# Column panels in four transfers of 32 partitions instead of one of 128, and the column sums added later

## The chip, the cores and the metric

The kernel runs on the 8 cores of one Trainium2 chip, each core with its own slice of the result and no exchange between them. The time is device microseconds of the slowest core, from one launch; the profile shows one execution of core 0, the slowest of its execution.

## The reference, cut to what matters

A graph layer on N = 8192 nodes with D = 256 features, a residual and a layer norm. All arrays are float32; `adj` has 8192 x 8192 entries (268 MB).

```
deg    = adj.sum(axis=1)
dis    = (deg + 1e-8) ** -0.5
a_norm = dis[:, None] * adj * dis[None, :]
out    = layernorm(x + (a_norm @ x) @ W.T + b)
```

Every row's degree is needed before that row's `x` can be scaled and used, and every core needs the degrees of all rows.

## The kernel before, in words

Core c owns 1024 output rows (8 panels of 128). It needs two things of `adj`. The first is the degree of all 8192 rows; for the 56 panels that it doesn't own ("far" panels) it reads the whole rows, 128 x 8192, which it sums and throws away. The second is its own 1024 rows, laid out transposed on the host as 64 panels of 128 partitions x 1024 "columns"; beside the columns of a panel lies that panel's 128 x 256 piece of `x`. For its 8 own panels these are loaded at the start (`own`); for the 56 far panels they come through `col_ring`.

The rows of a far panel j come in two chunks of 2 MiB (128 partitions x 4096), through `row_ring` with 4 slots. SP issues them (L223); each reuse of a slot waits until ACT (L221) and DVE (L222) have summed what lay in it, half of the chunk each (`sum_chunk`, L309 on ACT, L369 on DVE). DVE adds the partial sums to a degree (L375), Pool raises it to -0.5 (`power`, L252), ACT scales the panel's `x` with it (`scale`, L319, after the first chunk of the next panel), and PE multiplies the panel's columns with it into PSUM (`multiply`, L443). The last panel's rows come in five chunks of falling width.

The columns of four far panels are one group: one transfer of 128 partitions x 20 KB (2560 KB), issued by ACT in `load_cols` (L299) into one of 3 slots. Two groups are loaded ahead; group (j + 7) / 4 is issued after ACT's work on panel j, when j + 7 is divisible by four, and first waits until PE and Pool have used what lay in its slot. `col_landed` tells which semaphore count means that a panel's columns are there. Pool adds each panel's columns to a running sum, `col_sum` (`add_column`, L248), for the degrees of the own rows; `columns_added_by(j)` says how many panels it has added before `power(j)`: j + 6, up to 52, and the last four with panels 47 and 48. PE turns `col_sum` into the own degrees after panel 47 (L471), from where the own panels' products, the projection by `W` and the layer norm follow. The last three panels go straight through `x @ W.T` (L493), so that after the last degree little is left to do.

Queues: SP issues `own`, all rows and the output, ACT the constants and the columns. Both feed the same 16 DMA engines of the core. The order of everything else is written out by hand with semaphores.

Of the kernel before, what the change touches and what calls it, by code (L numbers as in the profile page):

```python
# [30 lines left out]
P = 128  # L31
# [5 lines left out]
FAR = N // P - OWN  # L37
# [11 lines left out]
SLOTS = 4  # L49
LEAD = 8  # L50
TOGETHER = 4
COL_SLOTS = LEAD // TOGETHER + 1
GROUP_COLS = TOGETHER * OWN_ROWS
COLX = OWN_ROWS + D
# [12 lines left out]
def chunks_of(j):  # L67

    widths = LAST_WIDTHS if j == FAR - 1 else (CHUNK,) * CHUNKS
    starts = [sum(widths[:c]) for c in range(len(widths))]  # L70
    return [(j * CHUNKS + c, start // CHUNK, slice(start % CHUNK, start % CHUNK + width))
            for c, (start, width) in enumerate(zip(starts, widths))]


def columns_added_by(j):

    return min(j + 6, FAR - TOGETHER) if j < FAR - LEAD - 1 else min(FAR - TOGETHER + 2 * (j - FAR + LEAD + 2), FAR)


def chunks_until(j):  # L80
# [4 lines left out]
def build_program():  # L85
# [3 lines left out]
    own_colx = nc.dram_tensor("own_colx", [OWN_LOADS, P, OWN // OWN_LOADS, COLX], F32, kind="ExternalInput").ap()  # L89
    far_colx = nc.dram_tensor("far_colx", [FAR // TOGETHER, P, TOGETHER * COLX], F32, kind="ExternalInput").ap()  # L90
    tail_xt = nc.dram_tensor("tail_xt", [P, TAIL, HALVES, P], F32, kind="ExternalInput").ap()
# [5 lines left out]
    with ctx:  # L97
        def sb(name, shape):
            return ctx.enter_context(nc.sbuf_tensor(name, shape, F32))

        def sem(name):
            return ctx.enter_context(nc.semaphore(name))

        row_ring = sb("row_ring", [P, SLOTS, CHUNK])
        col_ring = sb("col_ring", [P, COL_SLOTS, TOGETHER * COLX])
        own = sb("own", [P, OWN, COLX])
# [38 lines left out]
        def h_ps_half(h):  # L145
            return ps[:, h * (OWN_ROWS // BANK):(h + 1) * (OWN_ROWS // BANK), :]

        own_in = [sem(f"own_in{i}") for i in range(OWN_LOADS)]
        rows_in = [sem(f"rows_in{s}") for s in range(SLOTS)]
        cols_in = [sem(f"cols_in{s}") for s in range(COL_SLOTS)]  # L150
        consts_in = sem("consts_in")
# [40 lines left out]
        def col(j):  # L192
            first = j % TOGETHER * OWN_ROWS
            return col_ring[:, j // TOGETHER % COL_SLOTS, first:first + OWN_ROWS]

        def x_of(j):
            first = GROUP_COLS + j % TOGETHER * D
            return col_ring[:, j // TOGETHER % COL_SLOTS, first:first + D]

        def own_x(t):  # L200
            return own[:, t, OWN_ROWS:COLX]

        def rows_landed(n):

            return rows_in[n % SLOTS], 16 * (n // SLOTS + 1)

        def col_landed(j):
            return cols_in[j // TOGETHER % COL_SLOTS], 16 * (j // TOGETHER // COL_SLOTS + 1)

        block = ctx.enter_context(nc.Block())  # L210

# [1 line left out]
        @block.sync  # L213
        def _(sp):
            for i in range(OWN_LOADS):
                per = OWN // OWN_LOADS
                sp.dma_start(own[:, i * per:(i + 1) * per, :], own_colx[i, :, :, :]).then_inc(own_in[i], 16)  # L217
            for j in range(FAR):
                for n, half, columns in chunks_of(j):
                    if n >= SLOTS:  # L220
                        sp.wait_ge(act_summed, n - SLOTS + 1)  # L221
                        sp.wait_ge(dve_summed, n - SLOTS + 1)  # L222
                    sp.dma_start(row_ring[:, n % SLOTS, 0:columns.stop - columns.start], rows[j, :, half * CHUNK + columns.start:half * CHUNK + columns.stop])\  # L223
                        .then_inc(rows_in[n % SLOTS], 16)
            for g, (first, last) in enumerate(BATCHES):
                sp.wait_ge(act_normalised, sum(len(panels) for panels in ACT_NORMS[:g + 1]))
                sp.wait_ge(dve_normalised, g + 1)
                for pair in range(first // PAIR, last // PAIR):
                    sp.dma_start(out[pair, :, :, :], res[:, pair * PAIR:(pair + 1) * PAIR, :]).then_inc(out_stored, 16)
            sp.wait_ge(out_stored, 16 * (OWN // PAIR))  # L230
# [3 lines left out]
        def _(pool):  # L234
# [10 lines left out]
            def add_column(j):  # L245
                pool.wait_ge(*col_landed(j))
                pool.wait_ge(col_sum_done, OWN - 1 + j)
                pool.tensor_tensor(col_sum[:, :], col_sum[:, :], col(j), ALU.add).then_inc(col_sum_done, 1)  # L248
# [17 lines left out]
            for j in range(columns_added_by(-1)):  # L266
                add_column(j)
# [19 lines left out]
        @block.scalar  # L287
        def _(act):
            act.dma_start(wt_sb[:, :, :], w_t).then_inc(consts_in, 16)
            act.dma_start(bias_row[:, :], bias).then_inc(consts_in, 16)  # L290
            act.dma_start(xt_sb[:, :, :, :], tail_xt).then_inc(consts_in, 16)

            def load_cols(g):
                if g >= COL_SLOTS:
                    reused = (g - COL_SLOTS + 1) * TOGETHER
                    act.wait_ge(col_used, reused)
                    act.wait_ge(col_sum_done, OWN - 1 + reused)
                width = GROUP_COLS + D * min(TOGETHER, MAIN - g * TOGETHER)
                act.dma_start(col_ring[:, g % COL_SLOTS, 0:width], far_colx[g, :, 0:width])\  # L299
                    .then_inc(cols_in[g % COL_SLOTS], 16)  # L300

            for g in range(LEAD // TOGETHER):
                load_cols(g)

            def sum_chunk(j, c):
                n, _, columns = chunks_of(j)[c]
                part = row_ring[:, n % SLOTS, 0:(columns.stop - columns.start) // 2]
                act.wait_ge(*rows_landed(n))
                act.activation(part, part, ACT.Copy, accum_out=sums[:, j, 1 + 2 * c:2 + 2 * c])\  # L309
                    .then_inc(act_summed, 1)  # L310

            def scale(j):
                scaled = x_of(j) if j < MAIN else tail_y[:, j - MAIN, :]
                act.wait_ge(dis_done, j + 1)
                if j < MAIN:
                    act.wait_ge(*col_landed(j))
                else:
                    act.wait_ge(xw_read, 1)
                act.activation(scaled, scaled, ACT.Copy, scale=dis[:, OWN + j:OWN + j + 1]).then_inc(x_scaled, 1)  # L319

            def scale_own():
                act.wait_ge(own_dis_done, 1)
                act.wait_ge(residual_done, 1)
                for t in range(OWN):
                    act.activation(own_x(t), own_x(t), ACT.Copy, scale=dis[:, t:t + 1]).then_inc(own_x_scaled, 1)

            for j in range(FAR):
                for c in range(len(chunks_of(j))):
                    sum_chunk(j, c)
                    if c == 0 and j > 0:  # L330
                        scale(j - 1)
                    if c == 0 and j == OWN_AT:
                        scale_own()
                    if j == H_AT and c == CHUNKS - 1:
                        act.wait_ge(h_done, H_BANKS)
                        act.activation(h_t[:, 0, :].rearrange("p (i n) -> p i n", n=BANK), h_ps_half(0), ACT.Copy).then_inc(h_read[0], 1)
                if (j + 7) % TOGETHER == 0 and LEAD <= j + 7 < FAR:
                    load_cols((j + 7) // TOGETHER)
            for i, t in enumerate(SQUARED_BY_ACT):
                act.wait_ge(out_sum_done, t + 1)  # L340
                act.activation(squares[:, i, :], out_ps[t], ACT.Square, scale=1.0 / math.sqrt(D),  # L341
                               accum_out=mean_var[:, t, 1:2]).then_inc(squared, 1)
            for g, panels in enumerate(ACT_NORMS):
                act.wait_ge(rstd_done, g + 1)
                for t in panels:
                    act.activation(res[:, t, :], out_ps[t], ACT.Copy, scale=rstd[:, t:t + 1])\  # L346
                        .then_inc(act_normalised, 1)
# [3 lines left out]
        def _(dve):  # L351
# [13 lines left out]
            def sum_chunk(j, c):  # L365
                n, _, columns = chunks_of(j)[c]
                width = columns.stop - columns.start
                dve.wait_ge(*rows_landed(n))  # L368
                dve.tensor_reduce(sums[:, j, 2 + 2 * c:3 + 2 * c], row_ring[:, n % SLOTS, width // 2:width],  # L369
                                  AX_X, ALU.add).then_inc(dve_summed, 1)  # L370
# [160 lines left out]
```

## Time and profile before

| | |
|---|---|
| time, median of 3 runs | 827.25 us (826.27 to 827.73) |
| the profiled execution's own time | 826.95 us |
| its span (core 0, first to last instruction) | 825.4 us |
| spans of the 8 cores | 823.4 to 825.4 us |
| busy: PE / DVE / ACT / POOL | 44% / 34% / 31% / 23% |
| bytes moved, mean rate over the span | 278.35 MB, 337 GB/s |
| row queue (q1) / column queue (q10), share of the 16 DMA engines' span | 84.9% / 13.0% |

The 1.55 us between span and time lie around the program. A compute engine's busy share is an average over the span; the DMA engines' two shares add up to 97.9%.

### The profile page before, as it was taken

What the parts mean: (1) busy time and instruction counts of PE and PEld (TensorE: products, weight loads), DVE (VectorE), ACT (ScalarE), POOL (GpSimd) and SP (SyncE); (2) the same over time, 40 slices, a digit from 0 to 9 for tenths busy, and PEclk for the clock granted to TensorE, in tenths of its full rate; (3) what the DMA queues carried; (4) which work ended last, traced back from release to release, by engine and by line L of the source; (5) the groups of instructions that cost most, each with busy time, mean ns of one, the idle gap of its engine ahead of it and who ended that gap; (6) DMA issues with size and microseconds to landing.
All of it is one profiled execution on the core that took longest, in us unless ns stands there. A gap on an engine that the chain in (4) does not pass through costs nothing.

```text
span 825.4 us, 3054 instructions; the slowest of 8 cores (823.4 to 825.4 us)
## 1 busy us (share of the span) xinstructions
PE 364.4 (44%) x614; PEld 156.8 (19%) x614; DVE 281.4 (34%) x196; ACT 256.2 (31%) x307; POOL 193.7 (23%) x137
## 2 busy tenths in 40 slices
PE   0205252433544342635334444435352345369875
PEld 0202121211111111212111111112121112134354
DVE  0243432333333324323323233243243232343354
ACT  0122332332333323323323233233243232353344
POOL 0893211121211212111212121122112121340001
PEclk9857567575756777665767666657577676669998
DMA  8999999999999999999999999999999999999993
GB/s 271 340 343 344 343 341 344 343 347 344 339 348 344 347 345 347 345 347 343 348 343 351 344 349 347 337 345 347 345 349 343 351 343 347 334 350 346 347 337 119
DMA packets 19750, 278.35 MB, mean 337 GB/s; under 512 B 2193, under 2 KB 2322, under 8 KB 3346
## 3 DMA queue, kind: packets, MB, share of 16 engines
q1 hardware_dynamic: 17424, 241.18, 84.9%
q10 hardware_dynamic: 2306, 36.96, 13.0%
q14 instruction: 15, 0.12, 0.1%
q8 instruction: 5, 0.08, 0.0%
HBM read 277.09 MB, written 1.05 MB: 337 GB/s over the span
## 4 chain that ended last, share of the span: by engine, by line
DMA 89%; DVE 8%; issue 1%; PE 1%; ACT 0%; SPq 0%; POOLq 0%; DVEq 0%; ACTq 0%
DMA row_ring<-rows 89%; DVE sums L369 8%; PE ps L493 1%; DVE res_mean L387 0%; DVE res_mean L389 0%; DVE stats L405 0%; SPq L217 0%; POOLq L97 0%; DVEq L368 0%; ACT row_ring L309 0%; ACT squares L341 0%; ACT res L346 0%; SPq L222 0%; SPq L223 0%; ACT tail_y L319 0%
## 5 line engine op out<-in xcount | busy, mean ns | idle before, releaser
L443 PE MATMUL ps<-col_ring 128*128 128x512 f32 x424 | 306.6, 891 | 423.4 <-ACT col_ring L319 423.4
L369 DVE TENSOR_REDUCE sums<-row_ring 128x1 f32<-128x2048 f32 (+2 forms) x115 | 256.4, 2230 | 498.5 <-DMA row_ring<-rows 498.4
L309 ACT ACTIVATE row_ring<-row_ring 128x2048 f32<-128x2048 f32 (+2 forms) x115 | 214.5, 1865 | 521.5 <-DMA row_ring<-rows 521.4
L443 PEld LDWEIGHTS ps<-col_ring 128*128 128x128 f32 x424 | 119.3, 296 | 609.2 <-issue 609.2
L252 POOL TENSOR_TENSOR dis<-deg,minus_half 128x1 f32<-128x1 f32 x56 | 32.7, 584 | 596.4 <-DVE deg L375 596.4
L248 POOL TENSOR_TENSOR col_sum<-col_sum,col_ring 128x1024 f32<-128x1024 f32 x56 | 131.0, 2338 | 1.0
L443 PE MATMUL ps<-own 128*128 128x512 f32 x64 | 27.6, 592 | 0.0
L319 ACT ACTIVATE col_ring<-col_ring,dis 128x256 f32<-128x256 f32 x53 | 26.1, 493 | 2.1 <-POOL dis L252 2.1
L309 ACT ACTIVATION_READ_ACCUMULATOR row_ring<-row_ring 128x1 f32 x115 | 21.4, 186 | 0.0
L453 PE MATMUL ps<-wt_sb,xt_sb 128*128 128x256 f32 x12 | 5.3, 631 | 26.8 <-DVE wt_sb L358 26.8
L443 PEld LDWEIGHTS ps<-own 128*128 128x128 f32 x64 | 12.2, 190 | 15.3 <-issue 15.3
L261 POOL TENSOR_TENSOR col_sum<-col_sum,own 128x1024 f32<-128x1024 f32 x6 | 14.6, 2432 | 0.9
L493 PE MATMUL ps<-tail_y,col_ring 128*128 128x256 f32 x48 | 12.4, 421 | 2.4 <-ACT tail_y L319 2.4
L309 ACT ACT_TABLE_LOAD x1 | 1.3, 1283 | 36.8 <-DMA row_ring<-rows 36.8
L493 PEld LDWEIGHTS ps<-tail_y,col_ring 128*128 128x128 f32 x48 | 10.2, 216 | 4.4 <-issue 2.8
L375 DVE TENSOR_REDUCE deg<-sums 128x1 f32<-128x5 f32 (+1 forms) x56 | 8.8, 158 | 5.9 <-ACT row_ring L309 0.3
L453 PEld LDWEIGHTS ps<-wt_sb,xt_sb 128*128 128x128 f32 x12 | 3.9, 332 | 27.7 <-issue 26.8
L354 DVE TENSOR_REDUCE wt_mean<-wt_sb 128x2 f32<-128x512 f32 x1 | 0.7, 685 | 24.0 <-DMA xt_sb<-tail_xt 24.0
L481 PE MATMUL ps<-wt_sb,h_t 128*128 128x256 f32 x32 | 7.1, 381 | 1.9 <-DVE h_t L383 1.9
L257 POOL TENSOR_TENSOR col_sum<-own 128x1024 f32<-128x1024 f32 x1 | 2.3, 2342 | 21.4 <-DMA own<-own_colx 21.4
L481 PEld LDWEIGHTS ps<-wt_sb,h_t 128*128 128x128 f32 x32 | 6.0, 190 | 3.5 <-issue 2.7
L264 POOL TENSOR_TENSOR res<-own,bias_sb 128x2048 f32<-128x2048 f32 x1 | 4.5, 4482 | 0.0
(41 smaller groups left out, 47.7 us busy)
## 6 DMA issues: line engine op xcount, KB each, us to landing
row_ring<-rows SPq DMA_DIRECT2D x111, 2048.0 KB, 24.6
col_ring<-far_colx ACTq DMA_DIRECT2D x13, 2560.0 KB, 18.8
own<-own_colx SPq DMA_DIRECT2D x2, 2560.0 KB, 17.1
col_ring<-far_colx ACTq DMA_DIRECT2D x1, 2176.0 KB, 17.1
row_ring<-rows SPq DMA_DIRECT2D x1, 1024.0 KB, 17.8
out<-res SPq DMA_DIRECT2D x4, 256.0 KB, 2.6
row_ring<-rows SPq DMA_DIRECT2D x1, 512.0 KB, 12.6
xt_sb<-tail_xt ACTq DMA_DIRECT2D x1, 384.0 KB
```

Of the source, the lines that this page charges most:

```text
L248: pool.tensor_tensor(col_sum[:, :], col_sum[:, :], col(j), ALU.add).then_inc(col_sum_done, 1)
L252: pool.tensor_tensor(dis[:, OWN + j:OWN + j + 1], deg[:, OWN + j:OWN + j + 1], minus_half[:, 0:1], ALU.pow).then_inc(dis_done, 1)
L261: pool.tensor_tensor(col_sum[:, :], col_sum[:, :], own[:, t, 0:OWN_ROWS], ALU.add)\
L264: pool.tensor_tensor(res[:, :, :], own[:, :, OWN_ROWS:COLX], bias_sb[:, None, :].to_broadcast([P, OWN, D]), ALU.add).then_inc(residual_don ...
L309: act.activation(part, part, ACT.Copy, accum_out=sums[:, j, 1 + 2 * c:2 + 2 * c])\
L319: act.activation(scaled, scaled, ACT.Copy, scale=dis[:, OWN + j:OWN + j + 1]).then_inc(x_scaled, 1)
L369: dve.tensor_reduce(sums[:, j, 2 + 2 * c:3 + 2 * c], row_ring[:, n % SLOTS, width // 2:width], AX_X, ALU.add).then_inc(dve_summed, 1)
L375: dve.tensor_reduce(deg[:, OWN + j:OWN + j + 1], sums[:, j, 0:1 + 2 * len(chunks_of(j))], AX_X, ALU.add).then_inc(deg_done, 1)
L443: ins = pe.matmul(h_ps(h, i), x[:, h * P:(h + 1) * P], columns[:, i * BANK:(i + 1) * BANK], start=first, stop=last)
L453: ins = pe.matmul(xw_ps[:, k, :], xt_sb[:, k, h, :], wt_sb[:, h, :], start=h == 0, stop=h == HALVES - 1)
L481: pe.matmul(out_ps[t], h_t[:, h, t * P:(t + 1) * P], wt_sb[:, h, :], start=h == 0, stop=False)
L493: ins = pe.matmul(out_ps[t], col(MAIN + k)[:, t * P:(t + 1) * P], tail_y[:, k, :], start=False, stop=k == TAIL - 1)
```

## The change

A group's 2560 KB come as four transfers of 640 KB, each the 20 KB rows of 32 partitions (`quarter`), on the same queue. Quarter q of group (j + 8) / 4 is issued after ACT's work on panel j with q = (j + 8) mod 4, so that one goes out per panel, the first a panel earlier and the last two panels later than the whole group was issued. The two groups at the start and the last group (after panel 45, as before) are issued as four quarters in a row. A group's semaphore counts to 64 in place of 16. Because a group is complete only with its last quarter, Pool adds three panels later: `columns_added_by` is j + 3 in place of j + 6, so that five columns instead of two are added ahead of `power(47)`.

```diff
+QUARTER = P // TOGETHER
 def columns_added_by(j):
-    return min(j + 6, FAR - TOGETHER) if j < FAR - LEAD - 1 else min(FAR - TOGETHER + 2 * (j - FAR + LEAD + 2), FAR)
+    return min(j + 3, FAR - TOGETHER) if j < FAR - LEAD - 1 else min(FAR - TOGETHER + 2 * (j - FAR + LEAD + 2), FAR)
...
         def col_landed(j):
-            return cols_in[j // TOGETHER % COL_SLOTS], 16 * (j // TOGETHER // COL_SLOTS + 1)
+            return cols_in[j // TOGETHER % COL_SLOTS], 16 * TOGETHER * (j // TOGETHER // COL_SLOTS + 1)
...
-            def load_cols(g):
+            def load_cols(g, quarter):
...
-                act.dma_start(col_ring[:, g % COL_SLOTS, 0:width], far_colx[g, :, 0:width])\
-                    .then_inc(cols_in[g % COL_SLOTS], 16)
+                first = quarter * QUARTER
+                act.dma_start(col_ring[first:first + QUARTER, g % COL_SLOTS, 0:width],
+                              far_colx[g, first:first + QUARTER, 0:width]).then_inc(cols_in[g % COL_SLOTS], 16)
             for g in range(LEAD // TOGETHER):
-                load_cols(g)
+                for quarter in range(TOGETHER):
+                    load_cols(g, quarter)
...
-                if (j + 7) % TOGETHER == 0 and LEAD <= j + 7 < FAR:
-                    load_cols((j + 7) // TOGETHER)
+                if LEAD <= j + 8 < FAR - TOGETHER:
+                    load_cols((j + 8) // TOGETHER, (j + 8) % TOGETHER)
+                if j + 7 == FAR - TOGETHER:
+                    for quarter in range(TOGETHER):
+                        load_cols(FAR // TOGETHER - 1, quarter)
```

## Rows read from the trace of the kernel before

**Rows 1.** The chain that ended last: shares, and its last transfer.
```profile
DMA 89%; DVE 8%; issue 1%; PE 1%; ACT 0%; SPq 0%; POOLq 0%; DVEq 0%; ACTq 0%
...
786.46 21.03 DMA row_ring<-rows
```

**Rows 2.** DMA over the span: share and rate in 40 slices, queues.
```profile
DMA  8999999999999999999999999999999999999993
GB/s 271 340 343 344 343 341 344 343 347 344 339 348 344 347 345 347 345 347 343 348 343 351 344 349 347 337 345 347 345 349 343 351 343 347 334 350 346 347 337 119
DMA packets 19750, 278.35 MB, mean 337 GB/s; under 512 B 2193, under 2 KB 2322, under 8 KB 3346
...
q1 hardware_dynamic: 17424, 241.18, 84.9%
q10 hardware_dynamic: 2306, 36.96, 13.0%
```

**Rows 3.** Transfers by line: count, size, median us from issue to landing.
```profile
row_ring<-rows SPq DMA_DIRECT2D x111, 2048.0 KB, 24.6
col_ring<-far_colx ACTq DMA_DIRECT2D x13, 2560.0 KB, 18.8
...
row_ring<-rows SPq DMA_DIRECT2D x1, 128.0 KB, 2.5
```

**Rows 4.** ACT in order of time: chunk sums and column issues (start us, us).
```profile
346.92 1.91 ACT L309 ACTIVATE row_ring<-row_ring 128x2048 f32<-128x2048 f32 x1 [3.84 <-DMA row_ring<-rows]
347.07 0.33 ACTq L299 DMA_DIRECT2D col_ring<-far_colx  x1
...
355.23 1.91 ACT L309 ACTIVATE row_ring<-row_ring 128x2048 f32<-128x2048 f32 x1 [6.31 <-DMA row_ring<-rows]
...
366.51 1.91 ACT L309 ACTIVATE row_ring<-row_ring 128x2048 f32<-128x2048 f32 x1 [8.88 <-DMA row_ring<-rows]
...
372.80 1.91 ACT L309 ACTIVATE row_ring<-row_ring 128x2048 f32<-128x2048 f32 x1 [4.28 <-DMA row_ring<-rows]
...
403.28 1.91 ACT L309 ACTIVATE row_ring<-row_ring 128x2048 f32<-128x2048 f32 x1 [3.75 <-DMA row_ring<-rows]
403.43 0.33 ACTq L299 DMA_DIRECT2D col_ring<-far_colx  x1
```

**Rows 5.** Stretches of core 0: bounds, length, engines, then PEclk, DMA share, GB/s.
```profile
10.00:20.00 10.00, 0.00 (x0) 0.00 (x0) 0.00 (x0) 0.00 (x0) 0.00 (x0) 1.00 0.99 309
...
346.92:372.80 25.88, 9.18 (x13) 3.24 (x11) 7.17 (x5) 6.41 (x8) 5.71 (x4) 0.63 0.99 346
...
245.00:250.00 5.00, 5.00 (x6) 2.01 (x7) 0.00 (x0) 0.00 (x0) 0.00 (x0) 0.50 1.05 373
...
718.00:720.00 2.00, 1.20 (x3) 0.19 (x1) 1.54 (x2) 1.09 (x2) 0.21 (x1) 1.00 1.08 401
```

**Rows 6.** Who waited for whom: SP's queue, then ACT (us, times, longest).
```profile
SPq L221 <- ACT row_ring L309: 728.0, 111, 35.9
...
ACT row_ring L309 <- DMA row_ring<-rows: 521.4, 111, 10.8
```

**Rows 7.** PE's multiply of the panel before a column issue, and its lines.
```profile
343.22 6.67 PE L443 MATMUL ps<-col_ring 128*128 128x512 f32 x8 [6.24 <-ACT col_ring L319]
...
L443 PE MATMUL ps<-col_ring x424: 592/1057/1194, 61.8 to 791.1; 128*128 128x512 f32 x142
```

**Rows 8.** Pool around panels 46 to 48, in order of time.
```profile
707.84 0.55 POOL L252 TENSOR_TENSOR dis<-deg,minus_half 128x1 f32<-128x1 f32 x1 [16.54 <-DVE deg L375]
708.36 4.84 POOL L248 TENSOR_TENSOR col_sum<-col_sum,col_ring 128x1024 f32<-128x1024 f32 x2
719.79 0.55 POOL L252 TENSOR_TENSOR dis<-deg,minus_half 128x1 f32<-128x1 f32 x1 [6.59 <-DVE deg L375]
720.30 4.83 POOL L248 TENSOR_TENSOR col_sum<-col_sum,col_ring 128x1024 f32<-128x1024 f32 x2
731.77 0.55 POOL L252 TENSOR_TENSOR dis<-deg,minus_half 128x1 f32<-128x1 f32 x1 [6.63 <-DVE deg L375]
```

## The prediction

> **What bounds the kernel now.** I read the chain that ended last first. 89% of it is row transfers, and the last of them lands at 807.5 us [rows 1]; what follows, 18 us of sums, scaling, products and norms, the change doesn't touch. So the question is how fast the DMA engines deliver, not how fast anything computes. Second, the DMA rows of the page: all slices but the first and the last stand at 9 tenths, at 334 to 351 GB/s, and the two queues together hold 97.9% of the 16 engines' span [rows 2]. Third, ACT's row landings, which tell whether columns cost more than their bytes. From the chunk at 372.80 to that at 403.28 five chunks of 2.097 MB land with no columns under way: 10.49 MB in 30.48 us, 344 GB/s. From 346.92 to 372.80 three chunks land and one group of columns: 6.29 + 2.62 = 8.91 MB in 25.88 us, 344 GB/s [rows 4]. The stretch view gives 346 GB/s for the second [rows 5]. A burst of columns displaces rows byte for byte and costs nothing on top. Fourth, the waits: SP waits 728 us for ACT's sums, that is for a slot of the ring; ACT waits 521 us for rows [rows 6]. A row transfer takes 24.6 us from issue to landing while a chunk lands every 6.1 us [rows 3, 4], so about four are under way at all times. The engines never run dry.
>
> **The change part by part.** *Bytes.* The same 36.3 MB of columns (13 x 2.62 + 2.23) and 235 MB of rows. At one rate for both, nothing is gained or lost: 0 us.
>
> *Order of columns.* One burst in four panels becomes a quarter in each panel. The long gaps between chunks (8.3 and 11.3 us after a column issue, against 6.1 [rows 4]) turn into a moderate one per panel. Nothing on the path waits for an evenly spaced chunk, since the last row's landing is set by the sum of bytes: 0 us.
>
> *Number of transfers.* 14 become 56. ACT issues each in 0.33 us [rows 4]: 42 x 0.33 = 14 us more of ACT's queue, spread over 48 panels of some 14 us, in which ACT waits 521 us for rows anyway: 0 us. If that cover were gone, it would be the 14 us. On the engines a transfer ends with small packets. Rows of 128 partitions are 128 packets; 14 column transfers and the three of the constants make 14 x 128 + 128 + 128 + 1 = 2049 of q10's 2306, and the other 257 are 16 for each of 16 transfers and one for the single-partition bias. So 42 x 16 = 672 small packets are added, 3.4% of 19750 [rows 2]. Below: nothing. Above: 42 times the 2.5 us of the smallest row transfer from issue to landing, 105 us, if each stood alone [rows 3]; but each has rows queued behind and beside it. The nearest row is the transfer amid rows, the 344 GB/s with and without columns, which shows no charge per transfer: I take 0, and up to 2 us for the range.
>
> *The slot wait of quarter 0.* It now needs the panel just before to be multiplied, where the group needed the one before that. PE's multiply started at 343.22 and took 6.67 us, to 349.89 [rows 7]; ACT would reach the issue at 347.07 and stand until 349.9. Behind it are the next chunk's sums, for which the chunk lands at 355.23 [rows 4]: 5.3 us to spare. With every piece at its longest, 8 x 1.19 = 9.5 us [rows 7], the multiply ends at 352.8, still ahead. And if it were late, SP has about three chunks queued, 18 us of work. 0 us, every fourth panel.
>
> *Pool.* Each step adds one column as before (2.4 us of some 14), now column j + 2. Its group's last quarter is issued two panels, some 28 us, before that, against 18.8 us for a whole group [rows 3]: no wait. Before `power(47)` Pool adds five columns in place of two: 708.36 + 5 x 2.42 = 720.5, so `power(47)` slips from 719.8 to 720.5, and the two columns after it end by 726, ahead of `power(48)` at 731.8 [rows 8]. The own degrees wait for the same last column at the same place: 0 us.
>
> *Sum.* 826.95 us of the profiled execution plus 0, and some tenths for the packets: **827.4 us**. The execution stands 0.3 us under the median of 827.25, less than can be told: 0.2% of this kernel, 1.65 us, is about what a measurement tells from no change.
>
> **The rivals.** *Ports: a quarter of the partitions can't be written as fast as all of them.* In the transfer of 128 partitions each of the 16 engines can have a way into SBUF of its own. Should 32 partitions lie behind only half of the ways, the engines crowd there, and row packets queue behind column packets in the same engine. What price? Rows and columns share about equally while both run: from 355.23 to 366.51, at 346 GB/s, 3.90 MB came, 2.10 of them rows [rows 4, 5]. With x GB/s of each, the crowded half carries x/2 + x. The fastest stretch of 5 us shows 373 GB/s, so half the ways take at least 186 [rows 5]: x = 124, 249 in all, a quarter of 0.655 MB takes 5.3 us, and 5.3 x (1 - 249/344) = 1.5 us are lost. Over 56 quarters that is 82 us, the upper end (909 us). The stretch of 2 us at 401 GB/s [rows 5] moves it to x = 134, 1.1 us, 61 us (888). The lower end is 0: if half the ways take 1.5 x 172 = 258 GB/s, nothing crowds, and if the engines' rings hide it, too, since the four quarters of a group load all ways alike and four chunks are queued. The trace shows neither. Between 0 and 61 I take 30: **857 us**. Against it: nothing in these rows shows a way into SBUF as the limit; the rate stands at 344 whatever runs. For it: 344 is within 8% of the fastest 5 us, so little room is left for crowding.
>
> The Trainium skill bears on this rival ("SBUF — State Buffer", section "Door 1: The DMA port swizzle"): partitions 0 to 31, and also 0 to 63, reach 8 of the 16 ports, about 218 GB/s, so quarters 0 and 1 would crowd the same half, 2 and 3 the other. By that figure x would be 145, a quarter 4.5 us, 0.7 us lost each, and the sum, as an estimate from that page, some 40 us or 867 us. No run here shows it.
>
> *Gain: the start.* From 10 to 20 us the core gets 309 GB/s at full DMA share [rows 5]; the first slice shows 271 [rows 2]. If the eight smaller transfers avoid what holds the rate there, at most (344 - 271) x 20.6 us = 1.5 MB, 4.4 us, come back, of which 2.5 us precede any transfer. **825 us**. For it speaks only that the cause of the dip isn't shown.
>
> *Late adds or slot waits after all.* If rows bunch by more than the 5.3 us above, ACT stalls, and past 18 us of queued chunks each us counts. Some **830 us**; the reserve speaks against it.
>
> **How the numbers follow.** No change 0.44, ports 0.40, start 0.08, waits or packets 0.08. The first gives 0.37 within 0.2%, 0.03 faster, 0.04 slower; ports 0.37 slower, 0.03 within; the start 0.07 faster, 0.01 within; the last 0.05 slower, 0.03 within. Sum: faster 0.10, within 0.44, slower 0.46. The likeliest single case is no change, 827.4, with its own range 825.5 to 829.5. The whole range must hold the larger part of the ports: 825 to 860, which leaves out about a fifth of that case and half of the start's.
>
> **What would show it.** No change: slices stay at 340 to 350 GB/s, chunks are evenly spaced at about 7 us, q10 counts 2978 packets at about 13.0%, the last row lands near 807.5 us. Ports: rates fall below 330 in every slice, q10's share rises well above 13%, and the chunk that shares its time with a quarter lands over 1 us later than its bytes say. Waits: ACT's or Pool's idle time with PE or `far_colx` as releaser, and DMA slices below 9. A q10 count below 2978 would say that a quarter isn't spread over all 16 engines. The prediction is wrong if rows plus columns, 271 MB, no longer come at 344 GB/s.

## The result, and the profile after

The changed kernel takes 883.87 us (880.4 to 886.4, 8 runs) against 827.32 us: ratio 1.0683, 95% interval 1.0663 to 1.0703, 56 us slower. The profiled execution's span is 883.1 us on core 7, and the cores now end up to 18 us apart (864.9 to 883.1), where they ended within 2 us.

First the same DMA rows of the page as [rows 2], of the changed kernel:

```profile
DMA  8999999999999999999999999999999999999993
GB/s 261 221 223 287 305 314 316 301 354 299 346 324 330 314 333 327 359 304 352 333 324 321 357 314 357 284 349 331 334 309 337 331 365 293 287 330 348 348 347 139
DMA packets 20422, 278.35 MB, mean 315 GB/s; under 512 B 2865, under 2 KB 2994, under 8 KB 4018
...
q1 hardware_dynamic: 17424, 241.18, 79.4%
q10 hardware_dynamic: 2978, 36.97, 19.1%
```

The engines are as busy as before and move less. Turn the shares into time: the row queue held them for 84.9% of 825.4 = 701 us before and for 79.4% of 883.1 = 701 us now. The column queue held them for 13.0%, 107 us, and now for 19.1%, 169 us. All of the loss, 61 us of engine time against 58 us of span, sits in the packets of the columns, which take 1.57 times as long for the same bytes. It is so on all eight cores: 106 to 108 us of columns before and 162 to 169 now, 699 to 703 us of rows before and 688 to 701 now. The packet count rose by 672, as counted ahead: each quarter ends with 16 small packets, one for each engine if it is spread over all of them.

Where in time the loss lies is read from stretches of core 7 (bounds, length, engines, PEclk, DMA share, GB/s):

```profile
0.00:22.00 22.00, 0.00 (x0) 0.00 (x0) 0.00 (x0) 0.00 (x0) 1.02 (x11) 1.00 0.89 261
22.00:66.00 44.00, 6.31 (x14) 4.37 (x14) 8.15 (x7) 5.29 (x5) 28.39 (x11) 0.70 1.01 221
66.00:155.00 89.00, 30.57 (x40) 11.86 (x40) 28.99 (x19) 22.02 (x25) 17.64 (x12) 0.63 1.01 307
155.00:700.00 545.00, 218.75 (x294) 84.86 (x295) 174.87 (x111) 162.96 (x185) 104.18 (x73) 0.66 1.00 329
700.00:770.00 70.00, 27.93 (x36) 10.43 (x34) 19.06 (x13) 17.62 (x20) 13.31 (x10) 0.62 1.00 307
```

Against 344 GB/s these stretches lose, apart from the start-up, 44 x (1 - 221/344) = 16 us, then 10, 24 and 8 us. The eight quarters in a row at the start cost some 2 us each. The six that follow one by one until 155 us, the first of them issued at 63.66, cost 1.6 us each; the cores still issue them close together (the second at 82 to 87 us). The five of the last of these stretches, four of them in a row, cost 1.5 us each. The long middle loses least: 24 us for the 37 quarters issued in it, 0.6 us each.

The middle shows what differs there. In stretches of 8 us, two cores of the changed kernel:

```profile
core 2: us, PE busy (x) PEld busy (x) DVE busy (x) ACT busy (x) POOL busy (x), PEclk, DMA share, GB/s
...
360.00:368.00 8.00, 4.76 (x7) 1.66 (x5) 4.21 (x3) 3.78 (x3) 2.86 (x2) 0.71 1.01 426
...
392.00:400.00 8.00, 0.72 (x2) 0.00 (x0) 0.81 (x2) 0.74 (x1) 2.85 (x2) 0.88 0.98 258
core 3: us, PE busy (x) PEld busy (x) DVE busy (x) ACT busy (x) POOL busy (x), PEclk, DMA share, GB/s
...
360.00:368.00 8.00, 3.35 (x4) 1.50 (x5) 2.29 (x1) 2.40 (x3) 0.00 (x0) 0.50 0.91 287
...
392.00:400.00 8.00, 5.51 (x7) 2.44 (x8) 3.70 (x2) 3.82 (x4) 0.00 (x0) 0.50 0.96 375
```

In the first stretch core 3 has a quarter under way (issued at 353.60, landed at 365.3), core 2 none until it issues one at 364.90. In the second core 2 has one throughout (from 389.68 to 400.3), core 3 for half of it. The core with the quarter falls below 290 GB/s, and the other runs above the 344 that was the steady rate of all of them before. In stretches of 4 us of all eight cores, from 160 to 700 us, the mean is 281 GB/s where the core's own quarter is under way and 413 where none is. I read it so: what one core leaves, another takes up, if it has no quarter of its own just then. The cores began together and have drifted apart.

ACT's issues on core 7, compared with [rows 4], show the slot wait of quarter 0. Three of four quarters go out 0.15 us after the second chunk's sum starts. This one waits until 376.00, for PE, whose multiply of the panel before runs from 370.45 to 375.86:

```profile
373.20 1.91 ACT L312 ACTIVATE row_ring<-row_ring 128x2048 f32<-128x2048 f32 x1 [2.90 <-DMA row_ring<-rows]
...
376.00 0.32 ACTq L301 DMA_DIRECT2D col_ring<-far_colx  x1
378.93 1.91 ACT L312 ACTIVATE row_ring<-row_ring 128x2048 f32<-128x2048 f32 x1 [3.72 <-DMA row_ring<-rows]
...
388.49 1.91 ACT L312 ACTIVATE row_ring<-row_ring 128x2048 f32<-128x2048 f32 x1 [7.17 <-DMA row_ring<-rows]
388.65 0.32 ACTq L301 DMA_DIRECT2D col_ring<-far_colx  x1
```

The next chunk lands at 378.93, after the wait is over. It is covered, as forecast, with less to spare.

### The profile page after: what moved, and what is told of

It is laid out like the page before. It is cut to its first block, busy times and chain, and to the rows that moved or that the text cites. A ratio compares the mean times of both kernels' runs of the same rounds, so it can differ in the third digit from the quotient of the medians.

```text
span 883.1 us, 3162 instructions; the slowest of 8 cores (864.9 to 883.1 us)
## 1 busy us (share of the span) xinstructions
PE 367.1 (42%) x614; PEld 157.1 (18%) x614; DVE 279.8 (32%) x196; ACT 255.9 (29%) x307; POOL 193.8 (22%) x137
## 3 DMA queue, kind: packets, MB, share of 16 engines
q1 hardware_dynamic: 17424, 241.18, 79.4%
q10 hardware_dynamic: 2978, 36.97, 19.1%
## 4 chain that ended last, share of the span: by engine, by line
DMA 88%; DVE 8%; another core or an unknown queue 2%; issue 1%; PE 0%; ACT 0%; SPq 0%; DVEq 0%; POOLq 0%; POOL 0%; ACTq 0%
DMA row_ring<-rows 88%; DVE sums L375 8%; PE ps L499 0%; DVE stats L411 0%; SPq L218 0%; ACT row_ring L312 0%; POOLq L98 0%; DVEq L374 0%; POOL dis L253 0%; ACT squares L347 0%; SPq L223 0%; ACT res L352 0%; DVE mean_var L413 0%; DVE tail_y L406 0%
## 5 line engine op out<-in xcount | busy, mean ns | idle before, releaser
L449 PE MATMUL ps<-col_ring 128*128 128x512 f32 x424 | 310.4, 900 | 474.7 <-ACT col_ring L322 474.7
## 6 DMA issues: line engine op xcount, KB each, us to landing
col_ring<-far_colx ACTq DMA_DIRECT2D x4, 544.0 KB, 19.1
```

What stands on the lines that cost most here:

```text
L449: ins = pe.matmul(h_ps(h, i), x[:, h * P:(h + 1) * P], columns[:, i * BANK:(i + 1) * BANK], start=first, stop=last)
```

## The experiments

They ran on other chips of the same kind, where the kernel before takes about 841 us. Each ratio is to the kernel before on the same chip, so ratios are compared, not times.

**Which partitions: every fourth instead of 32 in a row.** The host arranges the rows so that the source stays 640 KB in a row.

```diff
-                act.dma_start(col_ring[first:first + QUARTER, g % COL_SLOTS, 0:width],
+                act.dma_start(col_ring[quarter::TOGETHER, g % COL_SLOTS, 0:width],
                               far_colx[g, first:first + QUARTER, 0:width])
```

> The changed kernel with one thing altered: a quarter is written to every fourth partition (q, q + 4, ...) instead of 32 in a row; its 640 KB still lie in a row in memory, the number, size, order and times of the transfers are those of the changed kernel. Theory P (32 partitions in a row are reached by only half of the ways into SBUF, so the engines crowd in their column packets): the loss goes, 826 to 830 us, ratio to before 1.00, and the column queue's share falls from 19.1% back to about 13%. Rival S (the 640 KB in a row in memory are what slows the read): stays at 884 us, ratio 1.068. Rival N (56 transfers with 672 more completion packets cost more than 14): stays at 884 us. Rival T (the later adds and the new waits): stays at 884 us.

Measured: ratio 1.0044 (1.0027 to 1.0062). The queues of this run:

```profile
q1 hardware_dynamic: 17424, 241.18, 85.2%
q10 hardware_dynamic: 2978, 36.97, 12.8%
```

With the same 2978 packets the column queue is back at 12.8%. Which partitions a transfer writes makes nearly all of the loss, not how many or how large the transfers are. A rest of some 4 us stays.

**Which memory rows.** The counterpart: 32 partitions in a row, every fourth row of the source, which the host arranges to match.

```diff
-                              far_colx[g, first:first + QUARTER, 0:width])
+                              far_colx[g, quarter::TOGETHER, 0:width])
```

> The other half of that swap: a quarter goes to 32 partitions in a row, as in the changed kernel, but its 32 rows of 20 KB are every fourth of the group's 128 in memory. Theory P: nothing comes back, 880 to 886 us, column queue at 19%. Rival S: back to 827 us. Rivals N and T: 884 us, so against P this run says nothing of them.

Measured: ratio 1.0647 (1.0594 to 1.0700), column queue 18.5% of 891.8 us. The order in memory isn't the cause.

**All partitions, a quarter of each row.**

```diff
+                part = width // TOGETHER
-                act.dma_start(col_ring[first:first + QUARTER, g % COL_SLOTS, 0:width],
-                              far_colx[g, first:first + QUARTER, 0:width])
+                act.dma_start(col_ring[:, g % COL_SLOTS, quarter * part:(quarter + 1) * part],
+                              far_colx[g, :, quarter * part:(quarter + 1) * part])
```

> The changed kernel with each of the four transfers carrying a quarter of every partition's row (128 partitions x 5 KB) instead of whole rows of 32 partitions; sizes, number, order and times as in the changed kernel. Theory P: 826 to 831 us, ratio 1.00, since every transfer reaches all partitions. Rival N: 884 us or more, since there are as many transfers and four times as many data packets. Rival T: 884 us.

Measured: ratio 1.0090 (1.0069 to 1.0111). Four times as many transfers and, in each group, four times as many data packets cost 0.9%. That is above what I had expected (831 us would be 1.005), and a small part of 6.8%.

**Transfers alone.** This kernel leaves out the whole computation and measures rates.

```
STAGES = [
    ([(ALL, range(0, 3))], []),                     # SP's loads, ACT's loads: (partitions, slots)
    ([(ROW0, range(0, 9))], []),
    ([(LOW, range(0, 5))], []),
...
    ([(ROW0, range(0, 9))], [(ROW2, range(0, 9))]),
    ([(ALL, range(0, 4))], [(ROW0, range(4, 9))]),
```

> A kernel of transfers alone, without the reference's computation: ten stages one after the other, each waiting for the one before; all rows are the 20 KB rows of the column groups. 1: three transfers of 128 partitions; 2: nine of partitions 0 to 31; 3: five of 0 to 63; 4: nine of every fourth partition; 5: nine of 0 to 15; 6: 0 to 31 on SP's queue beside 32 to 63 on ACT's; 7: 0 to 31 beside 64 to 95; 8: four of 128 on SP beside five of 0 to 31 on ACT; 9: the same beside every fourth; 10: four of 128 beside two of 128. Theory P: stage 1 runs at about 340 GB/s; stages 2 and 3 at about 344 / 1.57 = 219 GB/s (1.57 is the ratio of the column queue's engine time after and before, 19.1% of 883.1 us against 13.0% of 825.4); 4 like 1; 5 slower than 2; of stages 6 and 7 the one whose two blocks lie behind the same half runs at about 219 GB/s and the other faster; 8 at about 260 to 285 GB/s, 9 and 10 at 340. Rival N: stages 2, 4 and 5 are alike per transfer, and 3 lies between them and 1. The stages' own start and completion add some 2 us each, so rates are read as a little low.

The ten stages on core 1, from issue to issue (bounds, length, POOL, PEclk, DMA share, GB/s):

```profile
1.05:29.27 28.22, 0.00 (x0) 1.00 0.90 279
29.27:61.31 32.04, 0.00 (x0) 1.00 0.89 184
61.31:96.44 35.13, 0.00 (x0) 1.00 0.90 187
96.44:117.71 21.27, 0.00 (x0) 1.00 0.83 277
117.71:146.91 29.20, 0.00 (x0) 1.00 0.90 101
146.91:207.02 60.11, 0.00 (x0) 1.00 0.96 196
207.02:262.05 55.03, 0.00 (x0) 1.00 0.95 214
262.05:313.71 51.66, 0.00 (x0) 1.00 0.96 266
313.71:356.70 42.99, 0.00 (x0) 1.00 0.92 320
356.70:405.63 48.93, 0.00 (x0) 1.00 0.93 321
```

Partitions 0 to 31 come at 184 GB/s, and 0 to 63 at 187: twice the partitions, no more rate. Every fourth partition comes at 277, like all 128 (279, start-up included). Partitions 0 to 15 come at 101, about half of 0 to 31. Beside 128-partition transfers, 32 in a row bring the sum down to 266 GB/s, and every fourth leaves it at 320, as with whole groups (321). All of this is theory P, with rates 15 to 19% under the 219 and 340 that I expected of the first four stages; each stage's own start and completion is in them. Nor do fewer engines work: the mean busy share of the 16 is 0.89 to 0.90 with 0 to 31, 0 to 63 and 0 to 15, as with all 128. What grows is the time that a packet holds its engine.

The Trainium skill states this map ("SBUF — State Buffer", section "Door 1: The DMA port swizzle"): 0 to 31 and 0 to 63 reach the same 8 ports of 16, 0 to 15 reach 4; its own measurements of 1 MiB, 189, 196 and 104 GB/s, agree with these rows within 5%.

One stage contradicts the simple picture. Blocks of different halves side by side (0 to 31 beside 64 to 95) reach 214 GB/s, where blocks of the same half reach 196: 9% more, not twice as much. I read it so, and no run shows it: both queues run on the same engines, an engine has one packet in hand, and the engines go through the blocks nearly in step, so that they crowd in one half and then in the other. The next run fits this.

**The order 0, 2, 1, 3.**

```diff
-                first = quarter * QUARTER
+                first = (0, 2, 1, 3)[quarter] * QUARTER
```

> The changed kernel with the quarters in the order 0, 2, 1, 3, so that neighbours in the queue lie in different halves of the partitions (0 to 63 and 64 to 127). Theory P with engines that work one packet at a time and in step: an engine's column packets cost the same in any order, ratio 1.06 to 1.07. Rival O (what crowds is only two quarters of the same half in flight together, 0 with 1 and 2 with 3): the start and the last group lose less, some 10 us come back, ratio 1.055 or below.

Measured: ratio 1.0639 (1.0567 to 1.0712). The order is no remedy; the interval would still hold a gain of some us.

**The first two groups and the last one whole.**

```diff
             for g in range(LEAD // TOGETHER):
-                for quarter in range(TOGETHER):
-                    load_cols(g, quarter)
+                load_cols(g, 0)
...
-                    for quarter in range(TOGETHER):
-                        load_cols(FAR // TOGETHER - 1, quarter)
+                    load_cols(FAR // TOGETHER - 1, 0)
```

(`load_cols` loads all 128 partitions for these groups, and `col_landed` counts 16 for them.)

> The changed kernel with the two groups at the start and the last group loaded whole again (one transfer of 128 partitions each); the other 44 quarters, one per panel, stay. 12 of 56 quarters go. Theory P1 (a quarter costs more where several stand in one queue and all cores are there at once, because then nobody takes up what they leave; the profile of the changed kernel shows 220 GB/s from 22 to 66 us and 236 to 308 GB/s around the last group): half or more of the loss comes back, ratio 1.02 to 1.04 to before. Rival P2 (each quarter costs the same 1.0 us wherever it stands): 12 us of 56 come back, ratio 1.053. Against theory P altogether: ratio still 1.068.

Measured: ratio 1.0402 (1.0361 to 1.0443), at the edge of what P1 allowed and outside P2. 44 spread quarters cost 4.0%, 34 us here, 0.8 us each. The 12 others make up the difference to 6.8%, some 24 us, about 2 us each.

**Old times, four quarters at once.**

```diff
-                act.dma_start(col_ring[:, g % COL_SLOTS, 0:width], far_colx[g, :, 0:width])\
-                    .then_inc(cols_in[g % COL_SLOTS], 16)
+                for first in range(0, P, P // TOGETHER):
+                    act.dma_start(col_ring[first:first + P // TOGETHER, g % COL_SLOTS, 0:width],
+                                  far_colx[g, first:first + P // TOGETHER, 0:width]).then_inc(cols_in[g % COL_SLOTS], 16)
```

> The kernel before with one thing altered: each whole group of 2560 KB goes out as four transfers of 32 partitions in a row, all four at once at the old time; the times of issue and Pool's order are those of before. Theory P: the loss is there without the spread over panels, ratio 1.05 or more; with P1 it is larger than the change's 1.068, up to 1.10, since now every group is a burst in which the cores stand together. Rival T (the spread over the panels, the new slot wait and the later adds are the cost): ratio 1.00.

Measured: ratio 1.1352 (1.1292 to 1.1411), 114 us slower, more than the 1.10 that I had thought the most. 56 quarters at 2.0 us each: the price of the 12 above. In this run four cores stand in the same burst. Stretches of 8 us of cores 4 and 5 (6 and 7 show 219 and 203, 223 and 214):

```profile
core 4: us, PE busy (x) PEld busy (x) DVE busy (x) ACT busy (x) POOL busy (x), PEclk, DMA share, GB/s
...
352.00:360.00 8.00, 1.68 (x2) 0.84 (x3) 2.29 (x1) 2.40 (x3) 0.00 (x0) 0.50 1.01 212
360.00:368.00 8.00, 4.85 (x7) 1.69 (x5) 0.00 (x0) 0.00 (x0) 0.00 (x0) 0.71 0.99 228
...
core 5: us, PE busy (x) PEld busy (x) DVE busy (x) ACT busy (x) POOL busy (x), PEclk, DMA share, GB/s
...
352.00:360.00 8.00, 1.56 (x2) 0.84 (x3) 2.29 (x1) 2.40 (x3) 0.00 (x0) 0.50 0.97 207
360.00:368.00 8.00, 4.88 (x7) 1.69 (x5) 0.00 (x0) 0.00 (x0) 0.00 (x0) 0.71 1.02 225
```

While these four are in their bursts, none of them can take up what the others leave. Right after, core 2 still has a burst and core 3 doesn't:

```profile
core 2: us, PE busy (x) PEld busy (x) DVE busy (x) ACT busy (x) POOL busy (x), PEclk, DMA share, GB/s
...
368.00:376.00 8.00, 0.00 (x0) 0.00 (x0) 0.00 (x0) 0.00 (x0) 0.00 (x0) 0.66 1.04 227
...
core 3: us, PE busy (x) PEld busy (x) DVE busy (x) ACT busy (x) POOL busy (x), PEclk, DMA share, GB/s
...
368.00:376.00 8.00, 2.49 (x3) 1.18 (x4) 3.01 (x4) 2.69 (x6) 2.86 (x2) 0.50 1.01 430
```

The same execution shows what the burst costs on top. The column packets take 168 to 176 us of each core's engines, about as in the changed kernel, against 107 to 109 with whole groups on this chip (the run of Pool's part, below). The row packets took 710 to 713 us there. On cores 4 and 5, whose bursts go out within 2.2 us of each other until 678 us, they now take 771 and 768, and these cores end at 956.5 and 952.1 us. Core 3 issues the same bursts, but from 8 us ahead of core 2 (the third) to 30 us ahead (the last). Its row packets take 712 us, as without bursts, and it ends at 893.5 us, against 837.0 without bursts: about 1 us lost for a quarter.

**The same burst, every fourth partition.**

```diff
-                    act.dma_start(col_ring[first:first + P // TOGETHER, g % COL_SLOTS, 0:width],
+                    act.dma_start(col_ring[first // (P // TOGETHER)::TOGETHER, g % COL_SLOTS, 0:width],
```

> The burst of four quarters at the old times (ratio 1.135 with 32 partitions in a row), with every fourth partition in each quarter. Theory P: nearly all of the 113 us go, ratio 1.00 to 1.005. Rival B (four transfers at once in a queue are themselves the cost): stays above 1.10.

Measured: ratio 1.0056 (1.0039 to 1.0073). 13.5% shrink to 0.6% by the choice of partitions alone.

**Halves.** Two transfers of 64 partitions, in every second panel: in a row, and every second partition.

```diff
-                act.dma_start(col_ring[first:first + QUARTER, g % COL_SLOTS, 0:width],
+                act.dma_start(col_ring[first:first + 2 * QUARTER, g % COL_SLOTS, 0:width],      # in a row
+                act.dma_start(col_ring[quarter // 2::2, g % COL_SLOTS, 0:width],                # every second
```

> The changed kernel with two transfers of 64 partitions in a row (0 to 63, 64 to 127; 1280 KB each, one in every second panel) in place of four of 32. Theory P with the map that the transfer-only kernel showed (0 to 63 came at 187 GB/s, 0 to 31 at 184): 64 in a row reach no more ways than 32, so the loss stays, ratio 1.05 to 1.09, although the transfers are twice as large and half as many. Rival N (number of transfers): half the loss, 1.03. Rival H (the loss goes with the share of partitions left out): clearly under the change's 1.068, about 1.03.

> The same two transfers of 64 partitions, but every second partition instead of 64 in a row; the 1280 KB still lie in a row in memory. Theory P: no loss, ratio 1.00 to 1.005. Rivals N and H: the same ratio as 64 in a row.

Measured: in a row 1.0971 (1.0924 to 1.1017), every second 1.0009 (0.9997 to 1.0021). 64 partitions in a row are no better than 32. They are even worse than the change, somewhat above the range I gave. Perhaps it is that one transfer is twice as long, between the change's and the full burst; no run tests that.

**Pool's part alone.**

```diff
-    return min(j + 6, FAR - TOGETHER) if ...
+    return min(j + 3, FAR - TOGETHER) if ...
```

> The kernel before with only Pool's part of the change: it adds columns three panels later, j + 3 in place of j + 6. All theories that lay the loss on the transfers: ratio 1.00 within 0.2%. Rival T: above 1.005.

Measured: ratio 1.0007 (0.9993 to 1.0021). No cost shows.

## Why the prediction was wrong, point by point

**What bounds the kernel** was right: the DMA engines, with no idle time to give.

**Bytes** is the step that failed: "at one rate for both, nothing is gained or lost: 0 us". The 344 GB/s with and without columns in [rows 4, 5] was the rate of columns written to all 128 partitions. I carried it over to transfers of 32, which the trace didn't contain. In the profile after, a column byte costs 1.57 times its engine time, and the swap to every fourth partition takes that back. By the two ratios, 1.0683 and 1.0044, the step's term was not 0 but some 53 of the 56 us.

**The rival "ports"** named the mechanism, and most of its signs appeared: q10's share is far above 13%, and the rate is below 330 in 21 of 40 slices, though not in every slice, since a core gains while another loses. The price that I set, 30 us, was too small. The 61 us at the lower end of the working lie close to the 56 measured, in part by luck: I gave every quarter the same 1.1 us, and measured are 0.8 us for a quarter on its own and about 2 us in a burst. The halving to 30, and the range's end at 860, rested on the hope that the rings would hide the crowding. They don't: the engines had 2% of idle time, and the column packets took 61 us more of them. By the figure of the Trainium skill ("SBUF — State Buffer", section "Door 1: The DMA port swizzle"), about 218 GB/s through 8 ports, the estimate was 867 us, nearer, and still 17 us low.

**Its chance**, 0.40 against 0.44 for no change, rested on rows that couldn't speak of it. That "nothing in these rows shows a way into SBUF as the limit" was true, and no evidence: no transfer of fewer partitions, but for the one-row bias, was in the trace.

**Order of columns** was wrong by its own test: chunks land 5 to 11 us apart, not evenly. For the end it matters little: the run with every fourth partition issues in the same order and stays within 0.6% of the kernel before. **Number of transfers**: the 672 packets are there. With all ways reached, 42 more transfers leave 0.4% to 0.6%, and 14 more leave 0.1%, which is within the noise. My 0 to 2 us was short by about 2 us. **The slot wait** and **Pool**: right, 0 us as far as can be told. The first was seen and covered, and can hold no more than the 4 us that every fourth partition leaves; the second was measured alone.

Still open in part: the burst differs from the spread quarters both in standing in one queue and in that the cores meet. Core 3 of the burst run, which kept its bursts, drifted apart and lost about half, speaks for the meeting, and so do the quarters before 155 us, which cost 1.6 us though they go out one by one. Core 3 is one core of one execution, and a run that parts the cores on purpose wasn't tried.

## What to carry to other kernels

Split a transfer by the free dimension or by a stride over the partitions, not by a block of partitions: 64 in a row cost 9.7% here, every second partition 0.1%. In a kernel that the DMA engines bound, read the queues' shares as engine time, share times span, before and after; which queue grew says at once which packets became slower. And where the trace has no transfer of the new shape, its rate there is unknown, not equal: a rival whose price alone exceeds all other terms needs a range that reaches it.

## What the runs showed of the hardware

- Two transfers to different halves of the partitions, on two queues, together reach 214 GB/s, hardly more than two to the same half (196).
- A core slowed by its own transfers leaves bandwidth to another: 287 beside 426 GB/s and 258 beside 375, where all had 344 before; in the burst run 227 beside 430. With nearly the same engine time of the column packets (162 to 176 us), a quarter cost 0.8 us of time where cores had drifted apart and 2.0 us where they met; that the meeting is the reason is the likeliest reading, not tested by itself.
- Every fourth partition as a destination runs at the full rate (277 against 279 GB/s alone, 320 against 321 beside whole transfers).
